# A four-batch attention, FFN and state-space kernel: prologue order, a rope half in SBUF, and where the first FFN norm is made

### What does this kernel compute?

```python
x = x + attn_a(layernorm(x), wq_down, wq_up, wq_rope, q_norm_w, wkv_down, ...)   # x: 4 x 512 x 256, f32
x = x + ffn(layernorm(x), lut, gate_idx, up_idx, down_idx)     # weights are lut[idx], 16 entries
x = x + attn_b(layernorm(x), W_in, W_out, log_A, W_dt, b_dt)   # a scan along time
x = x + ffn(layernorm(x), lut, gate_idx, up_idx, down_idx)
# attn_a (low-rank queries and keys, 16 heads, causal):
q_c = rms_norm(x @ wq_down.T, q_norm_w)                        # rank 192
q_nope, q_pe = q_c @ wq_up.T, rope(q_c @ wq_rope.T)
kv_c = rms_norm(x @ wkv_down.T, kv_norm_w)                     # rank 64
k_nope, v = split(kv_c @ wkv_up.T);  k_rope = rope(x @ wk_rope.T)
out = softmax(causal(q @ k.T * scale)) @ v @ wo.T
```

### What does the change do?

The prologue makes N and R tasks for heads 0 to 7 first, then the first two feature-major copies and slot 0, then the tasks for heads 8 to 15; R tasks use banks 4 and 5. The index loads of GpSimd are issued once wo has landed. The statistics of batches 1 to 3 stand one by one behind the V tasks, their square root in slot 3, and the normalised rows of batch 1 in slots 3 and 4; the transposes of batch 1 go through bank 1 in slots 4 and 5, and its further preparation two slots later than before. In every unit, rope writes its rotated half to a tile in SBUF instead of PSUM bank 0, so that the next query product waits for three of its four steps. The layer norm of the first FFN step moves from batch 2 to slots 4 to 13 of the last batch, its transposes to slots 14 and 15. The squares of a down projection come one slot after its copy, and the query scaling is split over two slots.

```diff
--- before.py
+++ after.py
...
 TOKEN_AT = (0, 2, 3, 8, 10)
-NORM_AT = (1, 4, 5, 9, 11)
+NORM_AT = (1, 9)
...
-    u, m = (s, b + 1) if s < UNITS + 4 else (s - UNITS, BATCH if nb is None else nb + 1)
-    return (u, m) if m < BATCH else (-1, None)
+    u, m = (s, b + 1) if s < UNITS + 4 else (s - UNITS, BATCH + 1 if nb is None else nb + 1)
+    return (u - 2 * (m == 1), m) if m <= BATCH else (-1, None)
...
         q_tok = r2("q_tok", [P, 2, G, P], F32)
+        q_rot = r2("q_rot", [P, G, ROPE], F32)
         qt_hi = r2("qt_hi", [P, 2, G, P], F32R)
...
         r2p = Arena(nc, prep_at, late_at - prep_at)
+        dn_nat = r2p("dn_nat", [P, 5, DIM], F32)
         wqr = r2p("wqr", [P, HEADS // 2, QR + QB], F32)
-        dn_nat = r2p("dn_nat", [P, 3, DIM], F32)
         wkn = r2p("wkn", [P, HEADS, KR], F32)
...
         D_TASKS = [(dnat_in, 80, t_down(c), 6 + c) for c in range(CK)]
-        N_TASKS = [((qu_dup, k + 1) if p else (wqu_in[k], 16)) + ( t_nope(p, k), (0, 1, 6, 7)[2 * k + p]) for k in range(2) for p in range(2)]
-        R_TASKS = [(qr_dup, 1, t_rope(p, k), (0, 1, 6, 7)[2 * k + p]) for k in range(2) for p in range(2)]
+        N_TASKS = [((qu_dup, k + 1) if p else (wqu_in[k], 16)) + (t_nope(p, k), (0, 1, 6, 7)[2 * k + p])
+                   for k in range(2) for p in range(2)]
+        R_TASKS = [(qr_dup, 1, t_rope(p, k), 4 + p) for k in range(2) for p in range(2)]
+        Q_TASKS = N_TASKS[0:2] + R_TASKS[0:2] + N_TASKS[2:4] + R_TASKS[2:4]
...
-        TASKS = D_TASKS + N_TASKS + R_TASKS + W_TASKS + V_TASKS + G_TASKS + L_TASKS + S_TASKS
+        TASKS = D_TASKS + Q_TASKS + W_TASKS + V_TASKS + G_TASKS + L_TASKS + S_TASKS
...
+        REST_TILES = (BATCH - 1) * TB
+        def rest_stats(k):
+            e, tiles = nc.vector, slice(TB, BATCH * TB)
+            if k < REST_TILES:
+                if k % TB == 0:
+                    e.wait_ge(x_in_s[1 + k // TB], 16)
+                e.bn_stats(at_stats[:, TB + k, :], x[:, TB + k, :]).then_inc(at_bn, 1)
+            elif k == REST_TILES:
+                e.wait_ge(at_bn, BATCH * TB)
+                settle(2 * G)
+                for t in range(TB, BATCH * TB):
+                    e.bn_aggr(at_mv[:, t, :], at_stats[:, t, :]).then_inc(at_agg, 1)
+                e.wait_ge(at_agg, BATCH * TB)
+                e.tensor_scalar(at_v[:, tiles], at_mv[:, tiles, 1], LN_EPS, None, ALU.add).then_inc(at_ref, 1)
+            else:
+                rsqrt_step(k - REST_TILES - 1, at_ref, RSQRT + 2, at_v[:, tiles], at_r[:, tiles], at_t[:, tiles])
...
             nc.gpsimd.tensor_copy(wqr[:, :, QR:QR + QB], wqr[:, :, P:QR]).then_inc(qr_dup, 1)
+            pool.wait_ge(wv_in, 16)
+            nc.gpsimd.tensor_copy(wv2[:, :, 1, :], wv2[:, :, 0, :]).then_inc(v_dup, 1)
+            pool.wait_ge(wo_in, 16)
             for k, src in enumerate((gate_idx, up_idx)):
...
-            pool.wait_ge(wv_in, 16)
-            nc.gpsimd.tensor_copy(wv2[:, :, 1, :], wv2[:, :, 0, :]).then_inc(v_dup, 1)
...
                 nc.scalar.copy(cd[:, t, :], down_bank(b, t)[:, 0:DOWN]).then_inc(dp_cp, 1)
+            def mean_squares(b, t):
                 act.wait_ge(dp_cp, b * TB + t + 1)
                 for k, (c0, c1) in enumerate(((0, QR), (QR, QR + KR))):
...
-            def query_scale(b):
+            def query_scale(b, k):
...
                 do(out_high, s - 5)
+                u, m = ahead(s, b, nb)
+                if 5 <= u <= 8 and m < BATCH:
+                    mean_squares(m, u - 5)
                 do(exp, s - 3, 2)
...
-                if 4 <= u <= 7:
-                    down_copy(m, u - 4)
-                if u in (9, 10):
-                    act_xt_part(m + 1, u - 9, bank[1])
-                if u == 11:
-                    query_scale(m)
-                if 12 <= u <= 14:
-                    feature_high(m, u - 12)
                 do(normalise, s - 3, 0)
+                if m == BATCH:
+                    if u in (14, 15):
+                        act_xt_part(m, u - 14, bank[1])
+                else:
+                    if m == 1 and u in (2, 3):
+                        act_xt_part(1, u - 2, bank[1])
+                    if 4 <= u <= 7:
+                        down_copy(m, u - 4)
+                    if u in (9, 10) and m + 1 < BATCH:
+                        act_xt_part(m + 1, u - 9, bank[1])
+                    if 12 <= u <= 14:
+                        feature_high(m, u - 12)
                 do(normalise, s - 3, 1)
                 do(pt_high, s - 4, 2)
+                if u in (10, 11) and m < BATCH:
+                    query_scale(m, u - 10)
...
-            down_copy(0, 1)
+            for t in range(TB):
+                down_copy(0, t)
+                mean_squares(0, t)
...
-            act_tasks(act, N0, N0 + 1)
-            down_copy(0, 2)
-            down_copy(0, 3)
-            act_tasks(act, N0 + 1, W0)
-            for k in range(3):
-                feature_high(0, k)
+            act_tasks(act, N0, N1)
+            feature_high(0, 0)
+            feature_high(0, 1)
+            act_slot(0, 0, None)
+            act_tasks(act, N1, W0)
+            feature_high(0, 2)
             nc.scalar.activation(a_neg[:, :], a_neg[:, :], ACT.Exp).then_inc(a_exp, 1)
-            for s in range(LEAD):
+            act_tasks(act, *early_tasks(0))
+            for s in range(1, LEAD):
                 act_slot(s, 0, None)
                 act_tasks(act, *early_tasks(s))
-                if s == 3:
-                    act_xt(1)
...
                 q, raw = q_tok[:, n % 2, :, KR:P], heads(bank[0])[:, :, KR:P]
-                turned = heads(bank[0])[:, :, 0:KR]
                 cs = cos2[:, i:i + 1, :].to_broadcast([P, G, ROPE])
...
                 free_after(dve, q_rope, k)
-                nc.vector.tensor_tensor(turned[:, :, 0:half], raw[:, :, half:ROPE], s0, ALU.mult).then_inc(q_rope, 1)
-                nc.vector.tensor_tensor(turned[:, :, half:ROPE], raw[:, :, 0:half], s1, ALU.mult).then_inc(q_rope, 1)
+                nc.vector.tensor_tensor(q_rot[:, :, 0:half], raw[:, :, half:ROPE], s0, ALU.mult).then_inc(q_rope, 1)
+                nc.vector.tensor_tensor(q_rot[:, :, half:ROPE], raw[:, :, 0:half], s1, ALU.mult).then_inc(q_rope, 1)
                 dve.wait_ge(q_rope, k + 3)
-                nc.vector.tensor_tensor(q, turned, q, ALU.add).then_inc(q_rope, 1)
+                nc.vector.tensor_tensor(q, q, q_rot[:, :, :], ALU.add).then_inc(q_rope, 1)
...
+            def early_dve(k0, k1):
+                for k in range(k0, k1):
+                    dve_tasks(dve, k, k + 1)
+                    if V0 <= k < G0:
+                        for j in range(REST_TILES * (k - V0) // (G0 - V0), REST_TILES * (k + 1 - V0) // (G0 - V0)):
+                            rest_stats(j)
             def dve_slot(s, b, nb, early=(0, 0)):
...
+                    if b == 0 and s == 3 and k <= RSQRT:
+                        rest_stats(REST_TILES + k)
+                    if b == 0 and s == 3 and k > RSQRT and k <= RSQRT + 1 or b == 0 and s == 4 and k < TB - 1:
+                        at_norm(1, 0 if s == 3 else k + 1)
+                    if m == BATCH:
+                        if 4 <= u <= 13 and k in NORM_AT:
+                            if u == 4 and k == NORM_AT[0]:
+                                dve.wait_ge(x_add, 1 + TB)
+                            ln_step(len(NORM_AT) * (u - 4) + NORM_AT.index(k), BATCH, 0)
+                        return
                     if 4 <= u <= 7 and m + 1 < BATCH and k == 5:
                         at_norm(m + 1, u - 4)
-                    if 4 <= u <= 7 and m + 1 == BATCH and k in NORM_AT:
-                        if u == 4 and k == NORM_AT[0]:
-                            dve.wait_ge(x_add, 1 + TB)
-                        ln_step(len(NORM_AT) * (u - 4) + NORM_AT.index(k), BATCH, 0)
                     if 8 <= u <= 11 and k in TOKEN_AT:
...
                 if s >= 2:
-                    dve_tasks(dve, *early)
+                    early_dve(*early)
                 do(recip, s - 3, 0)
...
                 do(row_max, s - 2, 0)
-                if u in (9, 10):
-                    dve_xt_part(m + 1, u - 9, bank[1])
-                if 12 <= u <= 14:
-                    feature_low(m, u - 12)
+                if m == BATCH:
+                    if u in (14, 15):
+                        dve_xt_part(m, u - 14, bank[1])
+                else:
+                    if m == 1 and u in (2, 3):
+                        dve_xt_part(1, u - 2, bank[1])
+                    if u in (9, 10) and m + 1 < BATCH:
+                        dve_xt_part(m + 1, u - 9, bank[1])
+                    if 12 <= u <= 14:
+                        feature_low(m, u - 12)
...
                 if s < 2:
-                    dve_tasks(dve, *early)
+                    early_dve(*early)
                 between(10)
-                if b == 0 and s == 3:
-                    dve_xt(1)
                 do(qt_low, s - 1)
...
                 do(out_low, s - 4)
```

(176 more changed lines are left out.)

### What did one profiled run look like?

The page is one execution under the profiler, slowest core; times in us unless marked ns, Lnnn a source line. Parts: engine busy times, 40 slices in busy tenths (PEclk is TensorE's granted clock), DMA queues, the critical chain, the costliest instruction groups (busy, mean ns, idle before and its releaser), DMA issues.

```text
span 840.5 us, 15154 instructions
## 1 busy us (share of the span) xinstructions
PE 754.4 (90%) x4556; PEld 645.4 (77%) x4556; DVE 671.4 (80%) x2204; ACT 613.0 (73%) x1512; POOL 459.1 (55%) x388
## 2 busy tenths in 40 slices
PE   4757888989888999888999899998998999999998
PEld 3646777877877877777887788886787797887987
DVE  3677898898889898899889888896775878778643
ACT  3455999987899987788998799996536674765232
POOL 0599999999999999999999998000000000000000
PEclk9797999999999999999999999999999999999999
DMA  9800000000000000000000100000000000000000
GB/s 241 269 0 2 1 1 2 1 1 1 2 1 2 2 1 1 2 2 1 2 1 2 38 2 1 2 1 2 1 1 1 1 1 1 1 1 26 26 26 26
DMA packets 15377, 14.54 MB, mean 17 GB/s; under 512 B 5792, under 2 KB 14432, under 8 KB 15040
## 3 DMA queue, kind: packets, MB, share of 16 engines
q1 hardware_dynamic: 13792, 11.41, 4.8%
q0 software_dynamic: 624, 2.12, 0.8%
q10 hardware_dynamic: 880, 0.04, 0.1%
HBM read 11.46 MB, written 2.10 MB: 16 GB/s over the span
## 4 chain that ended last, share of the span: by engine, by line
PE 60%; DVE 17%; issue 11%; ACT 11%; DMA 0%; DVEq 0%; ACTq 0%; SPq 0%
PE bank L628 11%; PE bank L630 11%; PE bank L629 11%; PE bank L1515 6%; ACT prob L838 4%; DVE pt_lo L1169 2%; PE bank L1542 2%; PE bank L1544 2%; PE bank L1529 2%; PE bank L1478 2%; PE bank L1532 2%; ACT prob L818 2%; DVE bias_m L1116 1%; ACT pt_hi L847 1%; PE bank L593 1%
## 5 line engine op out<-in xcount | busy, mean ns | idle before, releaser
L759 POOL TENSOR_SCALAR hot<-raw_gu,lut 128x352 f32<-128x352 int32 x120 | 177.2, 1477 | 12.2
L765 POOL TENSOR_TENSOR total<-total,hot 128x352 f32<-128x352 f32 (+1 forms) x168 | 158.2, 941 | 14.0
L1116 DVE CUSTOM_DVE_ANT_0 bank<-bank,mask 128x128 f32<-128x128 f32 (+3 forms) x256 | 126.1, 495 | 40.4 <-issue 39.5
L818 ACT ACTIVATE prob<-bank,bias_m 128x128 f32<-128x128 f32 (+3 forms) x256 | 136.3, 532 | 22.4 <-DVE bias_m L1116 22.2
L1515 PE MATMUL bank<-ident,prob 128*128 128x128 f32 x640 | 99.1, 278 | 23.3 <-ACT prob L838 15.3
L1169 DVE TENSOR_TENSOR pt_lo<-bank,pt_hi 128x512 fp32r<-128x512 f32 x160 | 109.0, 682 | 8.8 <-ACT pt_hi L847 8.3
L847 ACT CAST pt_hi<-bank 128x512 fp32r<-128x512 f32 x160 | 93.9, 588 | 25.2 <-PE bank L1515 16.8
L838 ACT ACTIVATE prob<-prob,rden 128x128 f32<-128x128 f32 (+3 forms) x224 | 105.9, 540 | 1.8 <-DVE rden L1152 1.2
L1515 PEld LDWEIGHTS bank<-ident,prob 128*128 128x128 f32 x640 | 73.2, 140 | 41.1 <-ACT prob L838 24.6
L759 POOL TENSOR_SCALAR hot<-raw_dn,lut 128x352 f32<-128x352 int32 (+1 forms) x60 | 86.8, 1446 | 6.1
L628 PE MATMUL bank<-kt_hi,qt_hi 128*128 128x128 f32 (+3 forms) x256 | 87.1, 340 | 3.1 <-ACT qt_hi L830 1.7
(11 more groups left out here) (208 smaller groups left out, 2084.7 us busy)
## 6 DMA issues: line engine op xcount, KB each, us to landing
x<-in_L_attn_a_x_dram SPq DMA_DIRECT2D x4, 512.0 KB, 7.3
wo_nat<-in_L_attn_a_wo_dram SPq DMA_DIRECT2D x1, 2048.0 KB, 13.6
out_dram<-x SPq DMA_DIRECT2D x16, 128.0 KB, 1.8
wqu<-in_L_attn_a_wq_up_dram SPq DMA_DIRECT2D x2, 768.0 KB, 8.7
wqr<-in_L_attn_a_wq_rope_dram SPq DMA_DIRECT2D x4, 192.0 KB, 7.6
raw_dn<-in_L_ffn_down_idx_dram POOLq DMA_DIRECT2D x1, 688.0 KB, 10.7
raw_gu<-in_L_ffn_gate_idx_dram POOLq DMA_DIRECT2D x1, 640.0 KB, 7.6
raw_gu<-in_L_ffn_up_idx_dram POOLq DMA_DIRECT2D x1, 640.0 KB, 8.1
```

What stands on the lines that cost most here:

```text
L759: nc.gpsimd.tensor_scalar((hot if v else total)[:, 0:n], raw[:, c:c + n], float(v), lut[:, v:v + 1], ALU.is_equal, ALU.mult).then_inc(lut_ ...
L765: nc.gpsimd.tensor_tensor(dst, total[:, 0:n], hot[:, 0:n], ALU.add).then_inc(lut_sum, 1)
L818: nc.scalar.activation(prob[:, n % 2, h, 0:w], bank[2 + h % 2][:, 0:w], ACT.Exp, bias=bias_m[:, n % 2, h:h + 1], scale=-1.0, accum_out=den ...
L1116: nc.vector.tensor_tensor_reduce(out=bank[2 + h % 2][:, 0:w], in0=bank[2 + h % 2][:, 0:w], in1=mask[:, TB * P - w:TB * P], scale=1.0, scal ...
```

### How fast was the old version?

| what | value |
|---|---|
| time, median of 3 runs | 840.8 us (840.79 to 841.89) |
| the profiled execution | 842.3 us, span 840.5 us |
| PE / DVE / ACT / POOL busy | 754.4 / 671.4 / 613.0 / 459.1 us |
| chain that ended last | PE 60%, DVE 17%, issue 11%, ACT 11% of the span |
| granted clock of PE, mean | 0.986 of full speed |

### Faster or slower?

Run time went down by 1.3%.

The kernel takes 829.5 us (median of 4 runs, 827.74 to 832.26) against 840.8 us before: ratio 0.987, 95% interval 0.983 to 0.991. The profiled execution took 832.3 us, span 830.5 us, and is the slowest of the four; its mean granted clock is 0.973, where the two runs at 828 us have 0.983.

A forecast was written before the change was run, and what follows sets the result against it. Before steady attention, VectorE and ScalarE chains that TensorE awaits bind; from about 80 us, a ring of waits between the three. Terms -5, -1, -4 and -2 sum to -12 us, so 829 us; range 820 to 837.

The forecast's parts named there:

- the wait of the query product on rope: Every slot: 10.6 us of the query product's 13.0 us wait is for the last rope step; removal counted as -4 us.
- lost to the next wait: Every slot: part of the removed rope wait returns as the next wait of the ring, leaving -4 us.
- strewing the block of statistics: Prologue: statistics among eight wo tasks paced by ScalarE hide most of their 4.0 us; net -5 us.
- making half of the weights first: Prologue: first query product some 6 us sooner, but second weight half ahead of wo transposes, same total work; -1 us.
- the count of 3 us as paid back: Slots 3 and 4: square root and normalised rows, moved there, return 3 us of the prologue gain.
- about 6 us: Square root and normalised rows, moved from the prologue block to slots 3 and 4, where VectorE has some room.
- Moving the FFN norm into the last batch: Norm steps and transposes leave batch 2 for the last batch, which prepares no successor; -2 us.
- Later squares and split scaling: ScalarE's later squares of down projections and query scaling split over two slots: nothing counted.
- The index loads behind wo: GpSimd's index loads, issued after wo, delay it a few microseconds, off the path; no gain or loss counted.
- the other terms: Besides rope: strewn statistics -5 us, weight order -1 us, FFN norm -2 us; squares, scaling and index loads uncounted.

### Why was the prediction right, and where it was not?

The prediction of 829 us met 829.5 us, but that is luck: its terms did not hold, and their errors compensated one another.

1. The main cause of the 11.3 us is the wait of the query product on rope. With that wait put back alone, as one number, the kernel took 851.2 us (842.4 us for the kernel before, run beside it); with the rotated half back in PSUM as well, 844.0 us (841.0 us beside it). So this part is worth 14.5 us, and at a like mean clock (0.982 to 0.984) the difference stays: 842.2 and 843.0 us against 827.7 and 828.0 us. Everything else in the change together costs about 3 us (844.0 against 841.0 us, ratio 1.005 with an interval that lies above 1). Those executions had a lower clock than the kernel before, 0.974 to 0.986 against 0.982 to 0.990, and the one at 0.986 took 838.9 us: how much of the 3 us is the clock and how much the code stays open.

2. The prediction named that mechanism and gave it 4 us: it took the 10.6 us for which TensorE's query product visibly waited for the last rope step and counted over half of them as lost to the next wait. That term was mis-sized: it measured 14.5 us. One slot of the ring shows why, that of unit 40 in the kernel before (start, us, engine, line):

```profile
375.42 0.28 DVE L1134 TENSOR_TENSOR bank<-bank,sin 128x128 f32<-128x128 f32 x1
375.73 0.42 DVE L1136 TENSOR_TENSOR q_tok<-bank,q_tok 128x256 f32<-128x256 f32 x1
...
376.30 0.47 PE L1478 MATMUL bank<-wa_hi,qa_hi 128*128 128x512 f32 x1 [0.81 <-DVE q_tok L1136]
...
377.31 0.39 PE L1482 MATMUL bank<-wb_lo,qb_hl 128*128 128x512 f32 x1
377.53 0.28 PE L628 MATMUL bank<-kt_hi,qt_hi 128*128 128x256 f32 x1
...
378.10 0.43 DVE L1116 CUSTOM_DVE_ANT_0 bank<-bank,mask 128x256 f32<-128x256 f32 x1 [0.31 <-issue]
```

and of the same unit in the kernel after:

```profile
366.68 0.28 DVE L1165 TENSOR_TENSOR q_rot<-bank,sin 128x128 f32<-128x128 f32 x1
...
366.99 0.61 DVE L1167 TENSOR_TENSOR q_tok<-q_tok,q_rot 128x256 f32<-128x256 f32 x1
...
367.38 0.40 PE L1525 MATMUL bank<-wa_hi,qa_hi 128*128 128x512 f32 x1
...
368.32 0.39 PE L1529 MATMUL bank<-wb_lo,qb_hl 128*128 128x512 f32 x1
368.55 0.28 PE L649 MATMUL bank<-kt_hi,qt_hi 128*128 128x256 f32 x1
...
369.17 0.42 DVE L1148 CUSTOM_DVE_ANT_0 bank<-bank,mask 128x256 f32<-128x256 f32 x1
```

The last score row of the slot stands behind the query product in TensorE's list, and VectorE's last row maximum waits for that row. So the last rope step was waited for twice, by TensorE, which idled 0.81 us ahead of its query product here, and by VectorE itself, which idled 0.31 us ahead of that row maximum. The profile page before had the second half of the account, with 40.4 us of idle time before the row maxima:

```profile
L1116 DVE CUSTOM_DVE_ANT_0 bank<-bank,mask 128x128 f32<-128x128 f32 (+3 forms) x256 | 126.1, 495 | 40.4 <-issue 39.5
```

Between 100 and 520 us that wait fell from 31.2 to 13.2 us, and the fall lies in the row that the ring names: the idle time before the last of a slot's four row maxima fell from 18.7 to 2.9 us, and that before the first only from 9.4 to 8.4 us. With all four steps waited for again the wait was 32.5 us. After the change the query product starts before the last step has ended in 42 of the 55 units of that stretch, in none of 52 before.

3. The prologue was to give 6 us: 5 from strewing the block of statistics, 1 from making half of the weights first. Both failed. A unit is one of the 64 steps of attention, and its place in time is the start of ScalarE's copy of its query product. With the block put back alone the kernel took 827.3 us (842.4 us for the kernel before, run beside it) and with the old order of the weights alone 828.9 us, neither slower than the changed kernel's 829.5 us. The prediction saw the 8 us for which TensorE stood behind the block, and they are gone, though TensorE now stands 3.69 us, until 70.20 us, behind ScalarE's exponentials: with the norm moved back, where this wait is 3.35 us, unit 3 comes 5.4 us earlier than with the block. The step that failed is the count of 3 us as paid back: the slots 3 to 5, into which the square root and the normalised rows moved, took back 5.1 of the 5.4 us. What they took over was also larger than the "about 6 us" of the prediction: in the block everything behind the statistics lasted from 57.34 to 64.76 us, 7.4 us. At unit 6 four versions (the norm moved back, the old order of weights, the block put back, rope back in PSUM), with a granted clock of 0.99 or 1.00 from 35 to 45 us (0.77 with the old order), stand between 92.1 and 92.6 us, against 92.9 us before, where the clock was 0.67. How much of this is VectorE's strewn steps and how much TensorE's half clock from 70 to 80 us was not separated: with the block put back the clock was 0.52 there and 1.00 from 80 to 90 us, with the norm moved back 0.50 and 0.86. That the second half of the weights would take back most of the earlier first product was foreseen; it took back all of it by unit 3, although the first query product does start 6 us sooner, as forecast, where the clock allows it (31.44 instead of 37.52 us with the norm moved back).

4. In its profiled execution the changed kernel stands even 4.9 us behind at unit 6. TensorE ran at half clock from 35 to 45 us, and 32 matmuls of the second weight half took 6.92 us. The kernel with the norm moved back has the same prologue code, had the full clock there, took 4.33 us for these matmuls and reached unit 6 5.7 us earlier. Of these, 1.7 us were there before that stretch: its first query product started at 31.44 instead of 33.18 us. Already the down projection ran at another pace, in the changed kernel

```profile
16.18 0.47 PE L650 MATMUL bank<-down_lo,xt_hi 128*128 128x320 f32 x1
16.44 0.47 PE L651 MATMUL bank<-down_hi,xt_lo 128*128 128x320 f32 x1
```

and in the one with the norm moved back

```profile
16.15 0.31 PE L650 MATMUL bank<-down_lo,xt_hi 128*128 128x320 f32 x1
16.30 0.31 PE L651 MATMUL bank<-down_hi,xt_lo 128*128 128x320 f32 x1
```

though the granted clock is shown as 1.00 from 15 to 25 us in both. The two of the four runs with the lower mean clock (0.973 and 0.975) are the two at 831 to 832 us, the other two are at 828 us. TensorE was busy for 5.39 and 5.41 of the 10 us before 35 us in these two profiles, so that does not tell them apart; what makes the clock fall in one execution and not in another was not tried.

5. Moving the FFN norm into the last batch was to give 2 us, on the argument that the last batch prepares no successor. With the norm back in batch 2 the kernel took 826.7 us, 2.8 us less. In the traces the move took 4.0 us out of batch 2 and put 3.6 us into the last batch and 2.3 us behind it. A batch without a successor was no batch with room: it runs on the same ring. The difference of the medians is not clear of the spread, but a gain of 2 us is not what was measured.

6. Later squares and split scaling were counted as nothing. With them put back, and with each slot's first normalisation again behind ScalarE's steps for the next batch, the kernel took 832.7 us, 3.1 us more, and batches 1 and 2, which carry these steps, became 2.5 and 3.0 us longer while batch 3 kept its length. Together the three give some 3 us, with intervals that overlap; which of them does was not separated. Batch 2, which became 11.5 us shorter, is thus accounted for by the three undone one at a time: 4.7 us for rope, 4.0 us for the norm and 3.0 us for these steps, 11.7 us in all.

7. The index loads behind wo were put off the path, without a number; no run here tested them alone. GpSimd's last sum now ends at 528.3 us instead of 522.6 us, still ahead of TensorE's transposes of these weights, which start at 588.5 us.

The sum held because a rope term too small by some 10 us met the other terms, forecast as 8 us of gain together and measured as about 3 us of loss. The place of the gain was wrong too: the prediction called the prologue the clearest gain, and the slots gave it.

### What carries over to other kernels?

In a ring of engines, look at a removed wait from both ends: read who else waits for the engine that waits before you halve anything. The two idle times are not terms to add, though: here 10.2 us on TensorE and 18.7 us on VectorE, between 100 and 520 us, stood against 14.5 us of gain. Idle time ahead of a pipeline's start is worth little if what was moved out of it lands in the first slots of the same pipeline; compare the start of a late unit, not of the first, and look at the clock of both executions before you compare. Undo parts one at a time even when the total fits the forecast.

### What did the runs show of the hardware?

The last rope step reads two SBUF operands after the change, and its mean rose from 425 to 584 ns between 80 and 560 us, beside GpSimd, which was busy for 390 of the 420 us from 100 to 520 us. By its tile the step takes this (ns least, median, most, then first and last start), after the change and with the rotated half back in PSUM, where it has one SBUF operand:

```profile
L1167 DVE TENSOR_TENSOR q_tok<-q_tok,q_rot x64: 424/426/1216, 37.0 to 543.3; 128x256 f32<-128x256 f32 x64
L1168 DVE TENSOR_TENSOR q_tok<-bank,q_tok x64: 423/424/426, 34.9 to 551.2; 128x256 f32<-128x256 f32 x64
```

The median is unchanged; 25 of the 64 steps took over 440 ns, up to 1216 ns, all of them while GpSimd was at work, and with one operand in PSUM none did beside the same GpSimd work. With all four steps waited for, the step had a mean of 540 ns, 116 ns more than in PSUM; over 59 units that is 6.8 us. That is an estimate of what the SBUF tile costs when the step is waited for, and it is in the order of the measured difference, 7.2 us between 851.2 and 844.0 us, or 5.8 us when each is set against the kernel before run beside it. The Trainium skill, "SBUF — State Buffer", section "Who interferes with whom", states that a VectorE instruction with two SBUF inputs contends with a GpSimd instruction that reads SBUF; the trace agrees, with 1216 against 424 ns.

The same prologue code met two courses of the granted clock, 1.00 and 0.50 between 35 and 45 us, 5.7 us apart at unit 6, after TensorE had been busy for 5.41 and 5.39 of the 10 us before. The granted clock as shown does not tell the two apart before that: between 15 and 25 us it is 1.00 in both, yet the same matmuls took 0.31 us in one and 0.47 us in the other. The slow start does not settle what follows: with all four rope steps waited for, these matmuls also took 0.47 us, and the clock from 35 to 45 us was 0.96.
